# Attention over edge groups: the score fetch placed behind a group's last aggregation, the register load behind two products, the turned one-hot behind the exponential

## What was changed

On TensorE the fetch of group n + 2 moves from ahead of the aggregations of group n to behind them. On VectorE the register load of a group moves from the head of the step to behind the first two products. On ScalarE the turned one-hot of group n + 2 is made right behind the exponential of group n, ahead of the distances and score rows of group n + 3; before, the one of group n + 3 was made behind those.

```diff
--- before.py
+++ after.py
@@ -1136,15 +1136,17 @@
                 for n in range(3):
                     distance(n)
                     score_rows(n, n % 2)
-                    one_hot_turned(n)
+                    if n < 2:
+                        one_hot_turned(n)
 
                 for n in range(NG):
                     act.wait_ge(s_diff, n + 1)
                     act.activation(rows[n % 3][:, :, C:TW], diff[:, :, :], ACT.Exp).then_inc(s_exp, 1)
+                    if n + 2 < NG:
+                        one_hot_turned(n + 2)
                     if n + 3 < NG:
                         distance(n + 3)
                         score_rows(n + 3, (n + 3) % 2)
-                        one_hot_turned(n + 3)
 
             @block.vector
             def _(dve):
@@ -1162,7 +1164,6 @@
                 def step(n, w, lap):
                     u, v = w % 2, w % 3
                     f = p_f[u][:, 0:2 * H * G].rearrange("p (g s) -> p g s", g=G)
-                    tiles = tiles_of(nc, mybir.EngineType.DVE, m.tile_dst, n)
                     dve.wait_ge(s_fetch, n + 1)
                     dve.wait_ge(s_gath[v], lap * (16 * G) + 16 * G)
                     dve.tensor_tensor(zs[:, :, :], rows[v][:, :, C:TW], f[:, :, H:2 * H], ALU.add)
@@ -1184,6 +1185,7 @@
 
                     scale_rows(0)
                     scale_rows(1)
+                    tiles = tiles_of(nc, mybir.EngineType.DVE, m.tile_dst, n)
                     for g in range(G):
                         if not (isinstance(n, int) and n == 0 and g == 0):
                             dve.wait_ge(s_acc, n * G + g)
@@ -1214,8 +1216,6 @@
                 fetch(0, 0)
                 fetch(1, 1)
                 for n in range(NG):
-                    if n + 2 < NG:
-                        fetch(n + 2, n % 2)
                     for g in range(G):
                         k = n * G + g
                         if g % 4 == 0:
@@ -1225,6 +1225,8 @@
                             pe.wait_ge(s_acc, k - BANKS + 1)
                         pe.matmul(p_a[k % BANKS][0:P, 0:TW], hot[n % 3][:, g, :], rows[n % 3][:, g, :],
                                   start=True, stop=True).then_inc(s_agg, 1)
+                    if n + 2 < NG:
+                        fetch(n + 2, n % 2)
 
 
 def attention_sums(nc, m, acc, smax, z):
```

## The program it belongs to

```python
proj = (x @ Wp.T).reshape(-1, H, FO)
scores_src = jnp.sum(proj * a_src, axis=-1)
scores_trg = jnp.sum(proj * a_trg, axis=-1)
s = scores_src[src] + scores_trg[trg]
s = jax.nn.leaky_relu(s, negative_slope=0.2)
s = s - jnp.max(s)
exp_s = jnp.exp(s)
denom = jax.ops.segment_sum(exp_s, trg, num_segments=N)
attn = exp_s / (denom[trg] + 1e-16)
weighted = proj[src] * attn[:, :, None]
out = jax.ops.segment_sum(weighted, trg, num_segments=N)
```

## The kernel as it stood

| quantity | value |
| --- | --- |
| median of three runs | 8950.28 us (8937.82 to 8960.4) |
| the profiled execution's own time | 8874.88 us |
| its span, first to last instruction | 8873.0 us |
| mean granted TensorE clock | 0.808 of full |
| busy: PE / DVE / POOL / ACT | 71% / 58% / 39% / 21% |
| first and last fetch matmul (L1210) | 1452.4 and 4009.3 us |

### Its profile

One profiled execution on the slowest core, in us unless ns is written; L12 is line 12 of the kernel. 1 busy time (PEld: TensorE's weight loads), 2 busy tenths in 40 slices (PEclk: granted clock), 3 DMA queues, 4 the chain that ended last, 5 costly groups with the idle time before them and its releaser, 6 DMA issues. The chain is left out here.

```text
span 8873.0 us, 91637 instructions
## 1 busy us (share of the span) xinstructions
PE 6289.9 (71%) x26678; PEld 4501.8 (51%) x26678; DVE 5174.0 (58%) x11530; ACT 1821.7 (21%) x4446; POOL 3495.7 (39%) x3440
## 2 busy tenths in 40 slices
PE   5876664666666666662878968888888888852792
PEld 2454553555555555551444433444677777742561
DVE  7889985555555555557433246666666555663233
ACT  0332232222222222221222200000122222211120
POOL 0000003666666666660000045555566565634105
PEclk8987776766676667675989989999899888885896
DMA  2120002444444444441002322222222222222223
GB/s 71 40 75 6 0 1 58 107 104 106 106 106 105 105 107 105 105 102 40 0 6 86 128 92 70 70 73 75 80 84 82 79 82 80 82 52 86 72 63 102
DMA packets 310168, 664.16 MB, mean 75 GB/s; under 512 B 77964, under 2 KB 173950, under 8 KB 303213
## 3 DMA queue, kind: packets, MB, share of 16 engines
q0 software_dynamic: 180352, 455.22, 20.1%
q1 hardware_dynamic: 129367, 203.60, 6.7%
HBM read 545.66 MB, written 112.70 MB: 74 GB/s over the span
## 5 line engine op out<-in xcount | busy, mean ns | idle before, releaser
L1856 POOL DMA_INDIRECT ag_rows<-table,row_src x1612 | 1593.4, 988 | 2250.8 <-POOLq L955 1098.3
L1098 POOL DMA_INDIRECT at_rows<-table,row_dst x1612 | 1658.1, 1029 | 905.7 <-issue 453.5
L1210 PE MATMUL at_p_f<-at_near,at_hot_t 125*128 125x16 f32 x3224 | 706.9, 374 | 886.8 <-DVE at_diff L1173 765.4
L1210 PEld LDWEIGHTS at_p_f<-at_near,at_hot_t 125*128 125x128 f32 x3224 | 697.1, 331 | 934.3 <-issue 855.4
L1192 DVE TENSOR_TENSOR acc<-acc,at_p_a 125x264 f32 x1612 | 687.7, 427 | 762.8 <-PE at_p_a L1226 619.2
L1226 PE MATMUL at_p_a<-at_rows,at_hot 128*125 128x264 f32 x3224 | 1039.3, 486 | 27.8 <-DVE acc L1192 12.4
L1226 PEld LDWEIGHTS at_p_a<-at_rows,at_hot 128*125 128x125 f32 x3224 | 747.4, 243 | 277.0 <-DVE acc L1192 60.9
L2216 PE MATMUL mo_p_e<-ag_rows,ag_hot 128*125 128x256 f32 x2192 | 672.0, 433 | 284.4 <-DVE acc L2061 230.5
L2061 DVE TENSOR_TENSOR acc<-acc,mo_p_e 125x256 f32 x1096 | 459.6, 419 | 601.8 <-PE mo_p_e L2216 312.6
L2216 PEld LDWEIGHTS mo_p_e<-ag_rows,ag_hot 128*125 128x125 f32 x2192 | 403.8, 205 | 499.7 <-DVE acc L2061 367.6
L1965 DVE TENSOR_TENSOR mo_prod<-mo_far,mo_twice 125x256 f32<-125x256 f32 x1600 | 579.9, 419 | 50.9 <-issue 44.2
(11 more groups left out here) (450 smaller groups left out, 9843.4 us busy)
## 6 DMA issues: line engine op xcount, KB each, us to landing
at_wide<-node_t SPq DMA_DIRECT2D x124, 406.2 KB
table<-rt_row SPq DMA_DIRECT2D x50, 1000.0 KB
at_rows<-table,row_dst POOLq DMA_INDIRECT x1612
ag_rows<-table,row_src POOLq DMA_INDIRECT x1612
moe_in<-ones SPq DMA_DIRECT2D x1, 13440.0 KB
ex_space<-moe_in SPq DMA_DIRECT2D x105, 128.0 KB, 2.2
moe_out<-ex_space SPq DMA_DIRECT2D x105, 128.0 KB, 1.7
table<-row SPq DMA_DIRECT2D x50, 128.9 KB
```

Of the source, the lines that this page charges most:

```text
L1098: pool.indirect_dma_start(out=rows[n % 3][:, g, :], out_offset=None, in_=m.table0, in_offset=bass.IndirectOffsetOnAxis(ap=row_i[:, n * G + ...
L1210: mm = pe.matmul(p_f[u][:, 2 * H * g:2 * H * g + 2 * H], hot_t[:, g, :], near[u][:, g, :], start=True, stop=True)
L1856: pool.indirect_dma_start(out=rows[:, i % RING, j, :], out_offset=None, in_=m.table1, in_offset=bass.IndirectOffsetOnAxis(ap=row_i[:, 2 * ...
```

## On the chip

The edit saved 2.6% of the run time.

The kernel took 8719.29 us (median of four runs, 8691.17 to 8734.02) against 8951.58 us before, measured beside it: a ratio of 0.9738, 95% interval 0.971 to 0.9767. It is 232 us faster; 410 us were forecast, and the time lies above the forecast range of 8470 to 8670 us.

The account below looks back on a forecast made before the run. GpSimd's gathers were to bound the attention loop: 17.1 us a group plus some 0.3 us for late gathers, 17.4 instead of 20.7; 3.3 x 124 = 410 us saved, giving 8540 us, range 8470 to 8670.

Parts of the forecast that it names:

- The fetch behind the last aggregation runs while VectorE still adds: TensorE in the attention loop: the score fetch follows the last aggregation at once, during VectorE's last tile additions and score forming.
- VectorE's wait of 4.86 us for the first aggregation shrinks to that aggregation, about 2 us: VectorE, each attention group: the 4.86 us wait falls to the first aggregation alone, about 2 us, partly under the second product.
- The register load, 2.10 us, goes under other work: VectorE, ahead of a group's first sum: the 2.10 us load is hidden under the two products or the aggregation wait.
- VectorE's loop comes to about 15.4 us: VectorE's chain per attention group: about 20.5 - 2.1 - 3 = 15.4 us, so another engine sets the pace.
- GpSimd then sets the pace with 17.1 us of gathers: GpSimd in the attention loop: gathers with their issue gaps, 495.2 / 29 = 17.1 us a group, become the limit.
- GpSimd's wait of 3.8 us for aggregations vanishes: GpSimd, waiting for aggregations to free its buffers: 3.8 us a group goes, at most 470 us over 124 groups.
- gathers that stretch each other: GpSimd's gathers issued without pause: at 1.6 instead of 1.31 us each, 20.8 us a group, about 8965 us; slower: chance 0.03.

## Review

### Why the direction was right and the size wrong

The main cause, outright: the change let TensorE aggregate 4 us earlier in each group, counted from the start of VectorE's difference, but the completion signal of the first aggregation came no earlier: 8.6 us behind the difference instead of 7.8. While GpSimd gathers, the signals of the score fetch and of all behind it are held, and come out some 2 us behind the run of 13 gathers. So a group takes 13 gathers and a pause of 2.6 us, 19.2 us, where the gathers alone would take 16.7. With the gathers left out the same kernel took 8124 us, with plain transfers of as many bytes from SyncE 8122 us, 14.2 us a group in both, and once there were no gathers each fetch's signal came within 0.02 us.

Point by point, from the prediction:

- **The fetch behind the last aggregation runs while VectorE still adds.** Right. The aggregations start 1.94 us behind the start of the difference instead of 5.95 us. This move is the one that pays: with the fetch alone put back the kernel took 8915.47 us, 0.9976 of the one before.
- **VectorE's wait of 4.86 us for the first aggregation shrinks to that aggregation, about 2 us.** Wrong, and the step that the rest hung on. The wait became 5.86 us. The aggregation was over after 1.2 us (3205.43 to 3206.64), its signal came 6.7 us behind its start. Without gathers the wait was 0.81 us, so the reckoning holds for the order of the work; what it lacked was the lateness of the signals. The profile of before showed it, at the start of the loop: there the turned one-hot stood idle for 32.95 us, put down to "remote", behind a fetch that was long over, and started 2.15 us behind the last of 39 gathers.
- **The register load, 2.10 us, goes under other work.** It does, and behind the moved fetch that is worth nothing: with the load back at the head the kernel took 8723.3 us, the same as 8719.29. It was cut from a chain that no longer set the pace. What it is worth alone, in the kernel before, wasn't measured: in the run with the fetch alone put back, its 2.1 us came together with a fetch that started 1.8 us later, behind the turned one-hot.
- **VectorE's loop comes to about 15.4 us.** Near: 14.2 us, measured without gathers.
- **GpSimd then sets the pace with 17.1 us of gathers.** Right as to the engine; the gathers with their gaps take (406.7 + 113.9) / 31.2 = 16.7 us.
- **GpSimd's wait of 3.8 us for aggregations vanishes.** This is the term of the sum that was mis-sized, and it failed because the step on VectorE's wait did: both wait for signals of the same burst. It fell to 2.6 us. GpSimd waits for a signal that stays away while it gathers, so in every group it stopped before it could go on; that TensorE aggregated 4 us earlier took only a third of this wait away. With GpSimd's stop moved into the middle of the run, by a wait for the fetch's signal ahead of the eleventh gather, the pause stayed (8710.97 us, 19.16 us a group).
- **As the strongest way to end slower: gathers that stretch each other.** It did not come: 1.00 us each beside 1.03.

The sum: 20.65 us a group became 19.16 us, 1.49 us less. Over groups 8 to 117 GpSimd's pause, counted beyond its usual gap of 0.30 us, fell from 3.41 to 2.30 us, which is 1.11 of it, and its shorter gathers are 0.37 (1.030 to 1.002 us each). Over 124 groups that is 185 us, where 410 were forecast. The two profiles agree (the last difference starts at 3849 instead of 4039 us, from about the same start). The medians differ by 232 us. The other 47 us were not followed, and these two profiles can't settle them: the profiled execution of before, 8874.88 us, lay 77 us below that kernel's median, and its work behind the attention loop was 30 to 76 us shorter than in the other seven profiles.

What stays open is by what way a gather holds the signals. It is not the traffic (plain transfers do not), nor how closely the fetch matmuls stand (spread over the aggregations they hold those behind them just so, 18.98 us a group), nor a fixed latency (with the load at the head the signal came 4.4 us behind the first aggregation instead of 6.6). Nor is a pause of GpSimd's always what ends it: with the fetch spread, the fetch's own signal came while the next run of gathers was under way, and with the load at the head it came up to 0.9 us ahead of the last gather's end. And the very first fetch, also among gathers, signalled 0.01 us behind its end in two of the seven profiles with gathers and 0.55 to 1.3 us behind it in the others. Whether other work of GpSimd's than a gather holds signals wasn't tried. Which property of the fetch's matmuls matters (width, weight load, no signal of their own) wasn't tried.

### What to carry to other kernels

When an engine waits long behind work that the profile shows as finished, above all with "remote" or an unlikely transfer as the releaser, compare the time of the signal with the end of the work before counting on that wait to shrink. Where GpSimd issues gathers without pause next to small matmuls, look whether it stops behind each run for a signal that is long due; here each group was the run of gathers and then a stop of 1.6 to 2.3 us beyond the usual gap, and plain transfers from another queue, where the addresses allow them, had no such stop. Other kernels weren't measured. And price each move of a change on top of the others: of three here, the one whose idle time was plainest in the profile (2.10 us a group) gave nothing behind the moved fetch.

### What the runs showed of the hardware

- TensorE's signals lagged its matmuls by 9 us in the steady loop of the kernel after, by 1.6 us in that of the kernel before, and by 31.5 us once in the kernel before (33 to 35 us in the other kernels with gathers), and then came in order, 0.04 us apart; with no gather of GpSimd's about, they lagged by 0.01 us.
- Plain transfers from SyncE at 154 GB/s into the same buffers did not do this; GpSimd's gathers at 114 GB/s did.
- The load of 13 registers took VectorE's instruction stream 2.93 us. Ahead of its sums it cost 2.1 us. Behind the exponential it ran beside the products, 2.4 us, and cost nothing while the signals were late; where they were prompt, without gathers, it was what the first sum waited for, by some 0.4 us.
